# First batches prepared apart, block list by coded steps, shared block placed in the last beats of attention

## The diff under test

The beats before 0 go: `FIRST` is 0, and the first rows, small projections and stacks of batches 0 to 2 are made in a prelude or in beats 0 to 3, in PSUM banks of their own. The first two batches' rows are normalised by VectorE. Group 0 waits for the query stack alone. One of three value slots is preset in beat 2. Loads on the queues are put in another order. Router parts of the first three groups stand at the last step of a beat (one at step 2). The block list is made from a sum of coded steps in one masked product and one reduction, instead of a lookup with three products and three reductions of that size. The block biases come before the return places, and these are made in passes 3 to 10. The four chunks of the first shared block stand in beats LAST-3 and LAST-2, two chunks of the second go around the last batch's output, which has a bank of its own; weights of the first two routed blocks are loaded after the beats. ScalarE calls Silu once ahead of `activate(0)`.

```diff
-FIRST, LAST = -7, NG + 7
+FIRST, LAST = 0, NG + 7
...
+EARLY = {-9: 3, -8: 3, -7: 3, -6: 3, -4: 2, -3: 2, -2: 2}
+
+
 def batch_at(t, beat):
 
     b, rest = divmod(t - beat, PER)
-    return b if rest == 0 and known(b) else None
+    return b if rest == 0 and known(b) and b >= EARLY[beat] else None
 
 
 def rows_at(t):
 
-    if t == -4:
-        return 1
-    b = batch_at(t, -6)
-    return None if b == 1 else b
+    return batch_at(t, -6)
...
+    if (t, s) == (LAST - 3, 1):
+        return NG - 2
+    if s == 0 and group(t - 7) and (t - 7) % 2 == 0 and t - 7 < NG - 2:
...
-SPREAD = ((8, 3), (10, 3), (11, 0), (11, 3), (12, 0), (12, 2), (14, 3), (16, 3), (18, 3), (19, 0))
+SPREAD = ((8, 3), (10, 3), (11, 3), (12, 3), (13, 3), (14, 2), (14, 3), (16, 3), (17, 3), (18, 3))
 DENSE = ((8, 3), (9, 3), (10, 0), (10, 3), (11, 0), (11, 2), (11, 3), (12, 3), (13, 0), (13, 3))
 EXP_AT, POS_AT = (10, 10, 10, 9), (16, 16, 16, 12)
-LIST_AT = ((62, 3), (63, 3), (64, 0), (64, 1), (64, 2), (64, 3), (65, 0), (65, 1), (65, 2), (65, 3), (66, 0), (66, 1),
-           (66, 2), (66, 3), (67, 0), (67, 1), (67, 2), (68, 0), (68, 1), (68, 2), (69, 2))
-X_PARTS = ((0, 2), (2, 4), (4, 8), (8, 20), (20, 32))
+LIST_AT = ((61, 3), (62, 3), (63, 3), (64, 3), (65, 3), (66, 3), (67, 1), (67, 3), (68, 1), (68, 3))
+BACK_AT = (3, 4, 5, 6, 7, 8, 9, 10)
+CODE = 65536
+X_PARTS = ((0, 2), (2, 4), (4, 6), (6, 8), (8, 20), (20, 32))
...
+        ROWS_PS = [banks[(0, 4, 5)[b]] if b < 3 else banks[0] for b in range(B)]
+        SMALL_PS = [banks[5] if b == 1 else banks[1] for b in range(B)]
+        QS_PS = [(banks[5], banks[4])[b] if b < 2 else banks[1] for b in range(B)]
+        KS_PS = [(banks[6], banks[4])[b] if b < 2 else banks[1] for b in range(B)]
+        BIAS_PS = banks[6]
...
-                if t in (67, 68) and s == 0:
-                    if t == 67:
-                        sp.wait_ge(s_tab, 1)
-                        sp.wait_ge(s_pfill, NG)
-                    for part in range(2):
-                        load_weights(t - 67, part)
-
+
+            sp.wait_ge(s_tab, 1)
+            sp.wait_ge(s_pfill, NG)
...
                 load_rows(r_)
+                for part in range(2):
+                    load_weights(r_, part)
...
             def small_stacks(b):
 
                 kv, qc = smt[:, :, 0:RKV], smt[:, :, RKV:RKV + RQ]
+                pool.wait_ge(s_ms, b + 1)
+                nc.gpsimd.tensor_tensor(rs[:, :], rs[:, :], mhalf[:, :], ALU.pow).then_inc(s_rs, 1)
                 pool.wait_ge(s_rs, b + 1)
                 nc.gpsimd.tensor_tensor(kv, kv, rs[:, :].unsqueeze(2).to_broadcast([P, NT, RKV]), ALU.mult)\
                     .then_inc(s_kv, 1)
-                nc.gpsimd.tensor_tensor(qs[:, :, 1, :], qc, qs[:, :, 0, :], ALU.subtract).then_inc(s_small, 1)
+                if b:
+                    nc.gpsimd.tensor_tensor(qs[:, :, 1, :], qc, qs[:, :, 0, :], ALU.subtract).then_inc(s_small, 1)
...
+                invert_deviation(b)
+            preset_router()
+            small_stacks(0)
...
+                if (t, s) == (1, 3):
+                    small_stacks(1)
+                if (t, s) == (2, 3):
+                    invert_deviation(2)
+                    for j in range(NT):
+                        normal_row(2, j)
...
+            rows_high(0)
+            cast_identities()
+            small_high(0)
+            copy_query_weights()
+            rows_high(1)
+            put_query_stacks(0)
+            copy_rope_weights()
+            put_key_stacks(0)
+            sc.wait_ge(s_init, 2)
             for t, s in beats():
-                if (t, s) == (-5, 0):
-                    copy_query_weights()
-                if (t, s) == (-3, 0):
-                    copy_rope_weights()
-                    sc.wait_ge(s_init, 2)
-                if s == 2 and out_batch(t) is not None:
+                if (t, s) == (0, 3):
+                    small_high(1)
+                if (t, s) == (2, 0):
+                    read_biases()
+                if (t, s) == (3, 2):
+                    put_query_stacks(1)
+                    put_key_stacks(1)
+                if (t, s) == (3, 3):
+                    rows_high(2)
...
+            act_f(warm[:, :], mhalf[:, :], ACT.Silu).then_inc(s_table, 1)
+            sc.wait_ge(s_pv, NG)
             activate(0)
...
+            def first_rows(b):
+
+                dve.wait_ge(s_rstd, b + 1)
+                for j in range(NT):
+                    V.tensor_scalar(xn[:, b * NT + j, :], xres[:, b * NT + j, :], mv[:, b % 2, j, 0:1], rstd[:, b % 2, j:j + 1],
+                                    ALU.subtract, ALU.mult).then_inc(s_xn, 1)
...
+                if b == 0:
+                    V.tensor_tensor(qs[:, :, 1, :], qc, qs[:, :, 0, :], ALU.subtract).then_inc(s_small, 1)
...
+                steps.add(V.scalar_tensor_tensor(out=coded, in0=expert_no[:, :], scalar=float(CODE), in1=shift, op0=ALU.mult,
+                                                 op1=ALU.add))
+                steps.need()
+                steps.add(V.tensor_tensor(leap, coded[:, 1:SEGS + 1], coded[:, 0:SEGS], ALU.subtract))
...
-                steps.add(V.tensor_tensor(sel[:, :, 0:SEGS], by_block(block_no, SEGS), each(flat2(end), SEGS), ALU.is_ge))
+                steps.add(V.tensor_tensor(sel, by_block(block_no, SEGS), each(flat2(end), SEGS), ALU.is_ge))
                 steps.need()
                 yield
-                steps.add(V.tensor_reduce(seg, sel[:, :, 0:SEGS], AX.X, ALU.add))
+                steps.add(V.tensor_tensor(sel, sel, each(leap, SEGS), ALU.mult))
                 steps.need()
                 yield
-                steps.add(V.tensor_tensor(sel, by_block(seg, SEGS + 1), each(seg_no[:, :], SEGS + 1), ALU.is_equal))
+                steps.add(V.tensor_reduce(code, sel, AX.X, ALU.add))
                 steps.need()
                 yield
-                steps.add(V.tensor_tensor(val, sel, each(expert_no[:, :], SEGS + 1), ALU.mult))
-                steps.need()
+                steps.add(V.scalar_tensor_tensor(out=code, in0=block_no, scalar=float(SLOTS), in1=code, op0=ALU.mult, op1=ALU.add))
+                steps.need()
+                steps.add(V.tensor_tensor(bound, by_block(code, E - 1), each(code_of[:, :], E - 1), ALU.is_ge))
+                steps.need()
+                steps.add(V.tensor_reduce(no, bound, AX.X, ALU.add))
+                steps.need()
+                steps.add(V.tensor_copy(block_e[:, :], no))
+                steps.add(V.scalar_tensor_tensor(out=row, in0=no, scalar=-float(CODE), in1=code, op0=ALU.mult, op1=ALU.add))
+                steps.add(V.tensor_tensor(chosen, by_block(no, E), each(seg_no[:, 0:E], E), ALU.is_equal))
+                steps.need()
+                V.tensor_copy(block_row[:, :], row).then_inc(s_tab, 1)
                 yield
-                steps.add(V.tensor_tensor(sel, sel, each(shift, SEGS + 1), ALU.mult))
-                steps.need()
+
+                steps.add(V.tensor_tensor(parts, chosen.unsqueeze(2).to_broadcast([P, NB, FC, E]),
+                                          bias[:, 0:E * FC].rearrange("p (e c) -> p c e", c=FC).unsqueeze(1)
+                                          .to_broadcast([P, NB, FC, E]), ALU.mult))
                 yield
-                steps.add(V.tensor_reduce(no, val, AX.X, ALU.add))
-                yield
-                steps.add(V.tensor_reduce(row, sel, AX.X, ALU.add))
-                steps.need()
-                steps.add(V.tensor_copy(block_e[:, :], no))
-                steps.add(V.scalar_tensor_tensor(out=row, in0=block_no, scalar=float(SLOTS), in1=row, op0=ALU.mult, op1=ALU.add))
-                steps.add(V.tensor_tensor(chosen, by_block(no, E), each(seg_no[:, 0:E], E), ALU.is_equal))
-                steps.need()
-                V.tensor_copy(block_row[:, :], row).then_inc(s_tab, 1)
+                steps.add(V.tensor_tensor(second, chosen, each(bias[:, NE * FC:NE * FC + E], E), ALU.mult))
+                steps.need()
+                dve.wait_ge(s_sc[GROUPS - 1], 16 * 2 * GT)
+                steps.add(V.tensor_reduce(bsel[:, :, 0:FC], parts, AX.X, ALU.add))
+                V.tensor_reduce(bsel[:, :, FC:FC + 1], second.unsqueeze(2), AX.X, ALU.add).then_inc(s_bsel, 1)
                 yield
...
+            preset_values(0, V_SLOTS - 1)
+            normalise(0)
+            first_rows(0)
+            normalise(1)
+            split_small()
+            rows_low(0)
+            first_rows(1)
+            split_keys()
+            small_products(0, small[0])
+            split_query()
+            rows_low(1)
+            split_rope()
+            dve.wait_ge(s_wsplit, 6)
+            dve.wait_ge(s_rope, 16)
             for t, s in beats():
                 if s == 1 and group(t):
                     rotate(t)
...
                         negative_max(g)
                 if s == 1 and group(t):
                     rotate_turned(t)
-                if (t, s) == (-7, 3):
-                    normalise(0)
```

(150 more changed lines are left out.)

124 lines of the change are left out of this document (66 added, 58 removed).

## What the kernel has to compute

```python
xn = layernorm(x)
# attention, 16 heads, per head 8 content and 32 rotary columns
kv_c = rmsnorm(xn @ W_kv) * g_kv;  q_c = xn @ W_q
k_content, v, q_content = kv_c @ W_kdec, kv_c @ W_vdec, q_c @ W_qdec
k_rope, q_rope = rope(xn @ W_krope), rope(q_c @ W_qrope)
attn = softmax(causal(q @ k.T / sqrt(40))) @ v @ W_o
# experts: 8, two for each token, and a shared one
probs = softmax(xn @ Wg);  vals, idx = top_k(probs, 2);  cw = vals / (sum(vals) + 1e-9)
moe = sum_e cw[e] * (silu(xn @ W1[e] + b1[e]) @ W2[e] + b2[e]) \
      + 0.1 * (silu(xn @ Ws1 + bs1) @ Ws2 + bs2)
out = x + attn + moe
```

## Where the time went without the edit

| | |
|---|---|
| time, median of 3 | 718.98 us (717.71 to 720.65) |
| profiled execution | 720.41 us, span 718.7 us |
| busy: PE, DVE, ACT, POOL | 652.2, 537.8, 528.6, 430.5 us |
| mean granted clock of TensorE | 0.969 |
| chain that ended last | PE 59%, DVE 14%, POOL 11%, ACT 8%, issue 7%, DMA 1% |

### Profiler output for the unedited kernel

The page is one execution under the profiler, slowest core; times in us unless marked ns, Lnnn a source line. Parts: engine busy times, 40 slices in busy tenths (PEclk is TensorE's granted clock), DMA queues, the critical chain, the costliest instruction groups (busy, mean ns, idle before and its releaser), DMA issues.

```text
span 718.7 us, 16421 instructions
## 1 busy us (share of the span) xinstructions
PE 652.2 (91%) x5478; PEld 560.2 (78%) x5478; DVE 537.8 (75%) x1327; ACT 528.6 (74%) x1071; POOL 430.5 (60%) x440
## 2 busy tenths in 40 slices
PE   2699989899979999998999999976899999999994
PEld 1588878878868878887888888864688888888883
DVE  6387777686786787777778688788377777788895
ACT  3478868778868778886887888853577777777772
POOL 6677767788887878877687685840000000655773
PEclk9999999999998999998999999988699999999998
DMA  7203113032130321201210000235137777889753
GB/s 194 79 2 105 61 47 105 8 115 65 54 112 7 116 65 54 91 29 42 77 47 32 33 13 21 87 104 204 59 131 222 250 245 247 274 276 291 222 148 85
DMA packets 51953, 79.37 MB, mean 110 GB/s; under 512 B 6289, under 2 KB 31870, under 8 KB 51870
## 3 DMA queue, kind: packets, MB, share of 16 engines
q1 hardware_dynamic: 47198, 69.23, 30.0%
q0 software_dynamic: 4096, 8.40, 4.2%
q10 hardware_dynamic: 576, 0.69, 0.3%
HBM read 47.82 MB, written 29.88 MB: 108 GB/s over the span
## 4 chain that ended last, share of the span: by engine, by line
PE 59%; DVE 14%; POOL 11%; ACT 8%; issue 7%; DMA 1%; POOLq 0%; DVEq 0%; ACTq 0%; SPq 0%
PE bank L1578 6%; PE bank L1802 6%; PE projections L1738 5%; PE bank L1738 5%; PE bank L1629 4%; PE bank L1615 3%; PE bank L1806 3%; POOL QK L871 3%; PE bank L1618 3%; PE bank L1593 2%; PE bank L1596 2%; ACT heads_parted L945 2%; DVE mx L1164 2%; POOL heads_parted L766 2%; ACT QK L920 2%
## 5 line engine op out<-in xcount | busy, mean ns | idle before, releaser
L920 ACT ACTIVATE QK<-bank 120x512 fp32r<-120x512 f32 x256 | 154.9, 606 | 32.7 <-PE bank L1578 27.1
L914 ACT ACTIVATE prob<-bank 128x384 f32<-128x384 f32 x256 | 128.3, 501 | 56.6 <-PE bank L1618 56.4
L871 POOL DMA_INDIRECT QK<-expert_outs,out_at x64 | 67.2, 1050 | 159.4 <-DMA expert_outs<-prob 140.4
L1164 DVE TENSOR_REDUCE mx<-bank 128x3 f32<-128x384 f32 x256 | 140.9, 550 | 22.9 <-PE bank L1596 21.7
L1578 PE MATMUL bank<-identr,heads_parted 128*120 128x128 f32 x1024 | 138.1, 261 | 17.7 <-DVE mx L1164 11.6
L1578 PEld LDWEIGHTS bank<-identr,heads_parted 128*120 128x120 f32 x1024 | 106.6, 141 | 24.6 <-DVE mx L1164 13.6
L766 POOL TENSOR_TENSOR heads_parted<-rot,heads_parted 128x640 fp32r<-128x640 f32 x64 | 101.2, 1581 | 38.1 <-ACT heads_parted L945 37.5
L1480 DVE TENSOR_TENSOR QK<-vaug,QK 128x512 fp32r<-128x512 f32 x124 | 86.4, 698 | 41.6 <-ACT QK L1035 39.2
L761 POOL TENSOR_TENSOR rot<-rot,t 128x512 f32<-128x512 f32 x64 | 82.1, 1283 | 33.7 <-DVE t L1157 33.6
L1593 PE MATMUL bank<-QK 120*128 120x256 f32 x256 | 94.8, 370 | 4.8 <-DVE mx L1164 3.0
L1615 PE MATMUL bank<-QK 122*128 122x256 f32 x256 | 90.7, 355 | 3.5 <-DMA QK<-mT 3.4
(11 more groups left out here) (226 smaller groups left out, 1582.0 us busy)
## 6 DMA issues: line engine op xcount, KB each, us to landing
wb<-weight_parts SPq DMA_DIRECT2D x46, 512.0 KB, 4.8
weight_parts<-wb SPq DMA_DIRECT2D x18, 512.0 KB, 3.4
rot<-expert_rows SPq DMA_DIRECT2D x23, 256.0 KB, 4.3
expert_outs<-prob SPq DMA_DIRECT2D x23, 256.0 KB, 4.8
xn<-in_L_ffn_W SPq DMA_DIRECT2D x16, 256.0 KB, 4.0
xn_parts<-wb SPq DMA_DIRECT2D x16, 256.0 KB, 2.8
heads_parted<-xn_parts SPq DMA_DIRECT2D x8, 512.0 KB, 4.5
expert_rows<-zeros SPq DMA_DIRECT2D x15, 256.0 KB, 2.8
```

The lines of the kernel that those rows point to most:

```text
L871: nc.gpsimd.indirect_dma_start(out=gy[:, t, k, :], out_offset=None, in_=outs_d[0:READY[q] * SLOTS, :], in_offset=bass.IndirectOffsetOnAxis ...
L914: act_f(prob[:, g % 2 * HG + n, :], ST_PS[n % 2][:, 0:3 * P], ACT.Exp, scale=SCALE).then_inc(s_exp, 1)
L920: act_f(stacked(g, i), B_PS[bank_of(k)][0:KQ, :].rearrange("p (h t) -> p h t", h=HG), ACT.Copy)\
L1164: V.tensor_reduce(mx[:, g % 2, 0:3, n], B_PS[bank_of(k)][:, 0:3 * P].rearrange("p (a c) -> p a c", a=3), AX.X, ALU.max, negate=True).then_ ...
```

## A guess before measuring

TensorE was taken to bound the expert blocks, so an earlier end of attention comes straight off the time, with VectorE binding that end. Terms 4 + 6 + 4 = 14 us off 718.98 gave 705 us, 8 times in 10 within 698 to 713.

## On the chip

The edit saved 4.4% of the run time.

The changed kernel takes 687.34 us (median of 4, 686.12 to 688.39); the kernel before took 718.49 us beside it. The ratio is 0.9559 with a 95% interval of 0.9534 to 0.9584: 31 us less, where 14 were forecast. The profiled execution has a span of 685.2 us, that of the kernel before 718.7 us.

The account below looks back on a forecast made before the run.

Parts of the forecast that it names:

- Router parts moved to beat ends: Router work on VectorE, moved to the last steps of beats: counted at nothing.
- The start: Before group 0's projection: a shorter chain of waits takes 5 us off the first projection, counted as 4 us.
- The give-back by batch 1's work: In the first beats: batch 1's products and stacks still stand there, so 5 us was counted as 4.
- VectorE's relief at the end: Last attention beats: six passes and steps around them, about 8 us, move out, three more drop; counted at 6 us.
- A full VectorE: End of attention, 492 to 498 us: VectorE binds, busy 5.65 of 6 us while TensorE has 3.08.
- three as counted: Block list at the end of attention: the coded steps drop three passes of 0.9 us.
- The shared block in earlier beats: End of attention: its first six products, 2.93 us at half clock, fill idle beats with the clock kept up; 4 us.
- the whole end: End of the attention part: 6 us from relieving VectorE and 4 us from moving the shared block earlier.
- The return places in the passes: Expert blocks: VectorE, busy 14.62 of 20 us, can take the moved passes; rival: TensorE stalls 1.2 us each, 723 us.

## Looking back

### Why the prediction was right on the direction and wrong on the size

Forecast were 705 us, in 698 to 713; measured were 687.34 us, 31 us less than before where 14 were forecast. The gain has three sources: the places of the router's parts on VectorE (12.0 us), the end of the attention part (12.1 us) and its start (6 to 7 us). The first of these, which the forecast put at nothing, is the largest from a single edit and the main cause of the miss: 12.0 of the 17 us that the forecast fell short.

- **Router parts moved to beat ends, counted at nothing. This is the step that failed.** With the old places alone put back the changed kernel took 699.37 us, 12.0 us more; with the new places alone in the kernel before, that took 705.58 us against 719.55. Three times in the kernel a masked product and the sum behind it stood in front of the rotation and of the maximum on which TensorE waits. TensorE sat idle for 2.6 to 3.6 us and then ran at a granted clock of half for a while, and the beats took 10.79, 12.73 and 11.63 us where they now take 7.52, 7.55 and 7.52. With that product and the reduction of the ranks alone at beat ends, the other early parts in mid-beat, the kernel took 688.28 us. The forecast gave no reason for the nothing: the rows read for it lay at the start and at the end, and in the 40 slices of the page each such beat is averaged with others.
- **The start, counted at 4 us, gave 6 to 7.** The mechanism held: VectorE normalises in 0.61 us where GpSimd took 1.60, and the first projection waits for the query stack alone (17.25 to 11.59 us). The give-back by batch 1's work was over-counted: the following beats kept all 5.7 us and won 1.1 more, so that group 7 starts 6.8 us earlier. No run undid the start by itself, but the kernel before with the new router places took 705.58 us, and with the new start as well 699.48 us: 6.1 us.
- **VectorE's relief at the end, counted at 6 us, gave 2.4 to 2.7 by itself.** With the whole block list as it was, the kernel took 690.00 us, although VectorE was busy 41.96 us in the end stretch and not 29.62. A full VectorE was taken for the bound there, and it was one of two: with VectorE relieved, TensorE still waits 2.96 us for a DMA of the maxima, against 1.29 us with the old list. The new coding also drops four passes of 0.9 us over all blocks (seven became three), not three as counted.
- **The shared block in earlier beats was counted at 4 us.** Put back alone it left the kernel at 688.69 us (686.07 to 693.15), not told apart from 687.34; put back beside the old list it cost 3.8 us (693.77 against 690.00). List and chunks together are worth 6.4 us by the medians and 5.6 by the ratios. Whether the two parts are a plain sum is not shown: one by one they make 4.0 us by the medians and 6.4 by the ratios.
- **The last batch's output, the values of group 62, the Silu table and the weight loads were not counted at all.** Put back on top of list and chunks they took the kernel from 693.77 to 699.48 us. So the whole end is worth 12.1 us where 10 were forecast, near in size, but not by the terms. Of the 14.0 us that the end stretch itself shrank in the traces, 7.5 are TensorE's busy time (49.28 to 41.75 us, clock 0.81 to 0.93), the rest its idle time. Which of the four pieces carries the last 5.7 us was not tried.
- **The return places in the passes cost nothing,** as forecast: passes 2 to 20 start 33.5 us earlier throughout, with VectorE at 16.20 of 20 us.

Start 6.8, router places 12.0 and end 12.1 us make 30.9 of the 31.15 us measured, with the start from the traces; with 6.1 us for it they make 30.2.

### What to carry to other kernels

Work that is squeezed into a pipelined beat belongs where nothing that frees a TensorE bank waits behind it, and the bad places are found by laying equal beats side by side, not by the mean shares: one beat in sixteen was longer by 3 to 5 us. Price a TensorE stall at its idle time and again at what half clock costs after it: in the three beats TensorE was idle for 6.4 us more, and its matmuls took 6.2 us more. Before a full engine is called the bound, look at what TensorE would wait for next: here it was a DMA, and 12.3 us less work on VectorE gave 2.7 us.

### What the runs showed of the hardware

- A VectorE product with both inputs in SBUF was held back beside GpSimd's two-input operations and ended just behind them. The 128x512 bf16 product took 0.42 us alone and 2.44 us when GpSimd's subtraction stood in its time. In six such meetings in the kernels before and after, it ended 0.28 to 0.29 us after the GpSimd operation. GpSimd's indirect DMA issue beside it did not hold it back (0.42 us at 317.30 us, inside an issue from 317.07 to 318.03 us). The Trainium skill, "SBUF — State Buffer", "Who interferes with whom", says that a VectorE instruction with two SBUF inputs contends with a GpSimd instruction that reads SBUF; these traces agree.
- TensorE's clock fell from 2.4 to 1.2 GHz (granted 1.00 to 0.50) around single idle gaps of 2.60, 3.56 and 2.59 us, ahead of which it had been busy nearly all the time: 0.4 us behind the end of the first gap, and 0.7 and 1.1 us before the end of the other two. In the beat of the 3.56 us gap this cost 2.5 us of longer matmuls. With the old router places put back in the changed kernel, the same three gaps (2.59, 3.56, 2.59 us) were followed by the fall in all three cases, 0.6 to 1.6 us behind their end, so the first matmuls behind a gap still had the full clock. The Trainium skill, "TensorE: Matmul & The Clock Gate", "HAM oscillation — how this bites in real kernels", tells of waits after which the next work starts at the low clock; here that was so in two of the six gaps.
- How long the clock stayed low differed between kernels with the same work in the beat: the granted clock in beat 28 was 0.73 in the kernel before and 0.86 with the old places put back in the changed one. Single profiles of the end differ by more than the medians too: with the list's places old that stretch took 53.26 us, with the whole list old 50.21 us, while the medians are 689.71 and 690.00 us.
